# Attention values in two parts of 256 queries, with a pair of maximum matmuls between them

## Chip, cores and metric

One core of one Trainium2 chip. The metric is device microseconds of one execution of the program; the kernel before takes 2699.93 us, the median of 3 runs (2698.06 to 2702.78).

## What is computed

A memory-augmented attention layer and a gated feed-forward layer, each added to its input and layer-normalised. The part that the change touches is the attention over 16 persistent tokens, 1024 memory tokens and the 1024 inputs, with 16 heads of 16 features, for 4 sequences:

```python
scores = einsum('bhnd,bhmd->bhnm', q, k) / sqrt(dh)
scores = where(causal, scores, -1e9)
attn = softmax(scores, axis=-1)
o = einsum('bhnm,bhmd->bhnd', attn, v)
...
out = y[:, NPERSIST + Tt:, :]
```

Only the outputs of the 1024 input tokens are kept, so only their queries are computed, against all keys before them.

## The kernel before, in words

Stages follow one another: a scan over chunks that trains the memory, projections, attention, a mixing stage and the gated feed-forward. Attention runs over 16 units (`unit`, L1095), a unit being 4 heads (`GROUP`) of one sequence. A unit has two halves of 512 queries (`TILE`), and a half runs over blocks of 128 keys: 13 blocks in the first half, 17 in the second, 30 steps b in all. The last four blocks of a half are diagonal: they start at query 0, 128, 256 and 384 (`first`).

The softmax needs each query's largest score. It is found ahead, by separate maximum matmuls (`take_max`, L1037) that put scores of 128 queries by up to 512 keys in one of three PSUM banks (`MAX_BANKS`, in rotation); VectorE reduces each bank to one column, plainly (L1768) or with the causal mask on the diagonal chunk (L1765). The maximum of a whole half goes through three small VectorE operations (L1770 to L1776), is transposed on TensorE (`turn_max`, L1059) and is written into the query stack, so that the score matmuls (`scores`, L1074) give scores with the maximum taken off.

A step b of a unit issues on TensorE, in program order: the scores of block b + 2 in two pairs of matmuls, 64 rows of the array each, one pair for two heads; a pair of maximum matmuls after the second pair of scores; the values of block b (`values`, L1091); and a second pair of maximum matmuls. `max_schedule` deals the 120 maximum matmuls of a unit over three places of each step; place 0 is empty in every step, places 1 and 2 hold a pair each. Their widths differ: most are 512 keys, the first chunk of a query block is 16, 256, 272 or 400. They run ahead: from step 7 on they belong to the next unit. In steps 8 and 23 the transposes come first.

Values multiply the probabilities (128 keys by 512 queries) with v, 32 columns for each of four heads, so that the four heads use four column strips of the array; float32 takes two matmul records for each. ScalarE makes the probabilities (L1427, exponential, one instruction for each pair of heads), and GpSimd clears the part above the diagonal (L856). All engines run their own instructions in order and wait on semaphores: a maximum matmul on `max_taken` (its bank was read), scores on `exp_done`, values on `exp_done` or `cleared`, the exponential on `score_ready` and `pv_done`.

In this text M1, M2 are the maximum matmuls of place 1, M3, M4 those of place 2, S0 and S1 the two pairs of scores, V the values of a step.

Of the kernel before, what the change touches and what calls it, by code (L numbers as in the profile page):

```python
# [23 lines left out]
TILE = 512  # L24
# [6 lines left out]
FAST = 256  # L31
# [5 lines left out]
GROUP = 4  # L37
UNITS = B * HEADS // GROUP
VW = 32
# [134 lines left out]
def exp_blocks(ti):  # L174

    full = 1 + T // P + ti * (TILE // P)
    return [(k, 0, False) for k in range(full)] + [(full + j, P * j, True) for j in range(TILE // P)]


EXP_BLOCKS = [exp_blocks(ti) for ti in range(HALVES)]  # L180
BLOCKS_UNIT = sum(map(len, EXP_BLOCKS))
PAIR = 2
EXP_UNIT = BLOCKS_UNIT * GROUP // PAIR
NP_SLOTS = 6
# [58 lines left out]
def build(nc, xT, WqkvT, param0, PT, WaT, mix_w0, ffw0, cols0, x_tile, out_tile):  # L243
# [15 lines left out]
    with ctx:  # L259
# [29 lines left out]
        v_aug = [sb(f"v_aug{n}", [P, KEY_BLOCKS, GROUP * VW]) for n in range(2)]  # L289
# [69 lines left out]
        probs = sb("probs", [P, NP_SLOTS, PAIR, TILE])  # L359
# [102 lines left out]
        po_ps = ps[:, 7, :]  # L462
# [423 lines left out]
        def _(pe):  # L886
# [76 lines left out]
            for k in range(KD):  # L963
                mm = nc.tensor.matmul(vp_ps, pt[:, k, :], wa[:, k, 2 * D:3 * D], start=k == 0, stop=k == KD - 1)
# [64 lines left out]
            def max_entry(cycle, par, e):  # L1029
                pe.wait_ge(max_taken, MAX_UNIT * cycle + e + 1)  # L1030
                take_max(par, *MAX_CYCLE[e])
# [8 lines left out]
            def slot_free(u, i, last=False):  # L1040

                i -= 2
                if last and i >= 0 and SLOTS[i][:3] == ("turn", 1, 0):
                    i -= 2
                kind, after, x, pair = SLOTS[i]
                of = u + after - (i < 0)
                if kind == "turn":
                    pe.wait_ge(negT_copied, HALVES * of + x + 2)
                else:
                    pe.wait_ge(exp_done, EXP_UNIT * of + 2 * x + pair + 1)  # L1050

            def turn_max(u, ti):

                if u is not None:
                    slot_free(u, SLOT_OF[("turn", ti, None)])
                half = HALVES * (0 if u is None else u + 1 - ti) + ti
                pe.wait_ge(neg_ready, 2 * half + 2)
                for qt in range(TILE // P):
                    mm = nc.tensor.transpose(nt_ps[ti][0:2 * GROUP, qt * P:(qt + 1) * P], neg[:, qt, :, :].rearrange("p h c -> p (h c)"), ident[:, :])  # L1059
                mm.then_inc(negT_ready, 1)  # L1060

            def scores(of, par, b, pair):

                ti, s = BLOCK_LIST[b]
                k, first, _ = EXP_BLOCKS[ti][s]
                if s == 0 and pair == 0:

                    pe.wait_ge(neg_stored[ti], 16 + 16 * N_NEG * (of + 1))
                at = min(first, TILE - FAST)
                for e in range(PAIR):  # L1070
                    rows = slice(HEAD_ROWS * e, HEAD_ROWS * (e + 1))
                    dst = score_ps(b, pair)[:, e, :]
                    q0 = ti * TILE
                    mm = nc.tensor.matmul(dst[:, at:TILE], k_stack[par][rows, pair, k * P:(k + 1) * P],  # L1074
                                          q_stack[par][rows, pair, q0 + at:q0 + TILE], start=True, stop=True)
                mm.then_inc(score_ready, 1)

            def values(u, par, b):

                ti, s = BLOCK_LIST[b]  # L1080
                k, first, diagonal = EXP_BLOCKS[ti][s]

                if diagonal:
                    pe.wait_ge(cleared, CLEARED_UNIT * u + CLEARED[b] + PAIR)
                else:
                    pe.wait_ge(exp_done, EXP_UNIT * u + 2 * b + 2)
                if s == 0:
                    pe.wait_ge(o_copied, HALVES * u + ti + 1)
                for hl in range(GROUP):
                    p_t = probs[:, (2 * b + hl // PAIR) % NP_SLOTS, hl % PAIR, first:TILE]  # L1090
                    mm = nc.tensor.matmul(po_ps[VW * hl:VW * (hl + 1), first:TILE], v_aug[par][:, k, VW * hl:VW * (hl + 1)], p_t,  # L1091
                                          start=s == 0, stop=s == len(EXP_BLOCKS[ti]) - 1)
                mm.then_inc(pv_done, 1)

            def unit(u, v, par, last):  # L1095

                loaded = False

                def maxima(b, place):
                    nonlocal loaded  # L1100
                    for c, e in MAX_PLACES[PLACES * b + place]:
                        if c == 0:
                            max_entry(u, par, e)
                        elif not last:
                            if not loaded:

                                pe.wait_ge(unit_loaded[1 - par], 16 * N_UNIT * (v + 1 + par))
                                loaded = True
                            max_entry(u + 1, 1 - par, e)

                for b in range(BLOCKS_UNIT):
                    if b == TURN_STEP[1]:
                        turn_max(u, 1)
                    if b == TURN_STEP[0] and not last:
                        turn_max(u, 0)
                    for pair in range(GROUP // PAIR):
                        after, x = divmod(b + AHEAD, BLOCKS_UNIT)
                        if not (after and last):
                            slot_free(u, SLOT_OF[("scores", x, pair)], last)
                            scores(u + after, par ^ after, x, pair)  # L1120
                        maxima(b, pair)
                    values(u, par, b)
                    maxima(b, 2)

            pe.sem_inc(negT_ready, 1)
            pe.sem_inc(pv_done, NP_SLOTS // 2)
# [12 lines left out]
            for v in range(UNITS // 2 - 1):  # L1139
                for par in range(2):  # L1140
                    unit(v * 2 + par, v, par, False)
            unit(UNITS - 2, UNITS // 2 - 1, 0, False)
            unit(UNITS - 1, UNITS // 2 - 1, 1, True)


# [891 lines left out]
```

## Time and profile before

| | |
|---|---|
| median of 3 runs | 2699.93 us (2698.06 to 2702.78) |
| profiled execution, its time | 2702.51 us |
| its span | 2700.5 us |
| TensorE busy | 2508.2 us (93%), 14606 matmuls |
| VectorE busy | 1738.1 us (64%) |
| ScalarE busy | 1556.7 us (58%) |
| values, L1091 | 472.2 us busy, 3840 matmuls |
| maximum matmuls, L1037 | 616.8 us busy, 1920 matmuls |
| granted TensorE clock, mean | 0.982 |

Busy time of TensorE counts modelled ends of pipelined matmuls, so 93% does not mean that nothing waits: the weight loads of L1037 show idle time ahead of them. A row of a timeline merges like instructions; its first number is the start of the first, the second the time from that start to the last one's end.

### The profile page before, as it was taken

What the parts mean: (1) busy time and instruction counts of PE and PEld (TensorE: products, weight loads), DVE (VectorE), ACT (ScalarE), POOL (GpSimd) and SP (SyncE); (2) the same over time, 40 slices, a digit from 0 to 9 for tenths busy, and PEclk for the clock granted to TensorE, in tenths of its full rate; (3) what the DMA queues carried; (4) which work ended last, traced back from release to release, by engine and by line L of the source; (5) the groups of instructions that cost most, each with busy time, mean ns of one, the idle gap of its engine ahead of it and who ended that gap; (6) DMA issues with size and microseconds to landing.
All of it is one profiled execution on the core that took longest, in us unless ns stands there. A gap on an engine that the chain in (4) does not pass through costs nothing. (4 is left out here: it accounts for less than half of the span.)

```text
span 2700.5 us, 41447 instructions
## 1 busy us (share of the span) xinstructions
PE 2508.2 (93%) x14606; PEld 1572.5 (58%) x14606; DVE 1738.1 (64%) x3522; ACT 1556.7 (58%) x2211; POOL 206.7 (8%) x302
## 2 busy tenths in 40 slices
PE   7999999999999999999999999998989999999998
PEld 4557864333333333333333333988878888888886
DVE  3556567888888888888888884777752434234342
ACT  3335524666766676676667678675654444344442
POOL 4221000000000000000000013000000000000000
PEclk9999987999999999999999999999999999999999
DMA  4558871110111110111111011211122000000000
GB/s 162 202 208 282 292 269 55 62 37 31 63 62 63 59 62 28 41 63 63 63 59 63 16 53 45 69 54 61 40 103 85 24 24 21 3 23 23 23 16 8
DMA packets 105007, 201.10 MB, mean 74 GB/s; under 512 B 10338, under 2 KB 56674, under 8 KB 96482
## 3 DMA queue, kind: packets, MB, share of 16 engines
q1 hardware_dynamic: 104868, 199.31, 21.0%
q8 instruction: 79, 1.29, 0.2%
q14 instruction: 60, 0.49, 0.1%
HBM read 114.84 MB, written 83.90 MB: 74 GB/s over the span
## 5 line engine op out<-in xcount | busy, mean ns | idle before, releaser
L1427 ACT ACTIVATE probs<-ps 128x1024 f32<-128x1024 f32 (+3 forms) x960 | 847.7, 936 | 336.4 <-PE ps L1074 336.1
L1768 DVE TENSOR_REDUCE cmax<-ps 128x1 f32<-128x512 f32 (+4 forms) x1408 | 726.9, 569 | 140.3 <-PE ps L1037 136.1
L1037 PE MATMUL ps<-k_stack,q_stack 64*128 64x512 f32 (+4 forms) x1920 | 616.8, 450 | 91.2 <-DVE cmax L1765 63.6
L1037 PEld LDWEIGHTS ps<-k_stack,q_stack 64*128 64x128 f32 x1920 | 283.9, 188 | 615.4 <-DVE cmax L1768 399.6
L1091 PE MATMUL ps<-probs,v_aug 128*32 128x512 f32 (+3 forms) x3840 | 472.2, 564 | 0.1
L1765 DVE CUSTOM_DVE_ANT_0 masked<-ps,mask_qk 128x512 bf16<-128x512 f32 x512 | 332.6, 687 | 70.0 <-PE ps L1037 68.5
L1074 PE MATMUL ps<-q_stack,k_stack 64*128 64x512 f32 (+2 forms) x1920 | 327.5, 393 | 14.4 <-ACT neg_row L1417 8.1
L1239 PE MATMUL ps<-a_hi,ffw_rest 128*128 128x512 f32 x640 | 252.0, 394 | 0.3 <-PEq L1266 0.3
L1593 ACT ACTIVATE full<-ps,cols 128x512 f32<-128x512 f32 x128 | 88.3, 690 | 281.5 <-PE ps L1239 281.5
L1239 PE MATMUL ps<-a_lo,ffw_rest 128*128 128x512 f32 x640 | 249.1, 389 | 0.0
L1074 PEld LDWEIGHTS ps<-q_stack,k_stack 64*128 64x128 f32 x1920 | 188.2, 186 | 80.6 <-ACT probs L1427 40.6
L856 POOL TENSOR_SCALAR_AFFINE_SELECT probs<-probs 128x256 f32<-128x256 f32 x256 | 103.4, 410 | 1345.9 <-ACT probs L1427 1343.5
L1239 PE MATMUL ps<-b_hi,ffw_rest 128*128 128x512 f32 x512 | 199.2, 389 | 0.0
L1239 PE MATMUL ps<-b_lo,ffw_rest 128*128 128x512 f32 x512 | 199.2, 389 | 0.0
L1950 DVE TENSOR_TENSOR a_lo<-full,a_hi 128x512 fp32r<-128x512 f32 x64 | 44.3, 692 | 177.5 <-ACT a_hi L1594 177.5
L1950 DVE TENSOR_TENSOR b_lo<-full,b_hi 128x512 fp32r<-128x512 f32 x64 | 44.3, 691 | 157.2 <-ACT b_hi L1594 157.2
L1239 PEld LDWEIGHTS ps<-a_hi,ffw_rest 128*128 128x128 f32 x640 | 120.1, 188 | 27.2 <-issue 2.1
L1239 PEld LDWEIGHTS ps<-a_lo,ffw_rest 128*128 128x128 f32 x640 | 120.1, 188 | 26.5 <-issue 1.7
L1091 PEld LDWEIGHTS ps<-probs,v_aug 128*32 128x32 f32 x3840 | 75.7, 108 | 99.2 <-issue 77.0
L1155 PE MATMUL ps<-k_stack,mix_w_hi 128*128 128x256 f32 x768 | 126.2, 287 | 3.8 <-DVE q_stack L1827 2.8
L1155 PEld LDWEIGHTS ps<-k_stack,mix_w_hi 128*128 128x128 f32 x768 | 106.0, 191 | 7.8 <-DVE q_stack L1827 4.0
L1239 PE MATMUL ps<-x_hi,ffw_first 128*128 128x512 f32 x256 | 103.5, 404 | 7.5 <-issue 7.2
(224 smaller groups left out, 3108.7 us busy)
## 6 DMA issues: line engine op xcount, KB each, us to landing
k_stack<-k_hi SPq DMA_DIRECT2D x32, 544.0 KB
v_aug<-v_aug SPq DMA_DIRECT2D x16, 1088.0 KB
ffw_in<-ffw SPq DMA_DIRECT2D x8, 1408.0 KB, 8.8
ffw_hi<-ffw_hi_st SPq DMA_DIRECT2D x8, 1408.0 KB, 4.8
ffw_lo<-ffw_lo_st SPq DMA_DIRECT2D x8, 1408.0 KB, 5.7
k_stack<-k_lo SPq DMA_DIRECT2D x16, 544.0 KB
v_aug<-vx_st SPq DMA_DIRECT2D x32, 256.0 KB, 3.4
v_aug<-vm_st SPq DMA_DIRECT2D x32, 256.0 KB, 3.8
```

The source lines that it names most:

```text
L856: nc.gpsimd.affine_select(out=p_t, in_=p_t, compare_op=ALU.is_ge, fill=0.0, base=0, pattern=[[0, PAIR], [1, P]], channel_multiplier=-1).th ...
L1037: nc.tensor.matmul(chunk_ps[(ti, m)][:, 0:w], q_stack[par][rows, hl // 2, q0:q0 + P], k_stack[par][rows, hl // 2, first:first + w], start= ...
L1074: mm = nc.tensor.matmul(dst[:, at:TILE], k_stack[par][rows, pair, k * P:(k + 1) * P], q_stack[par][rows, pair, q0 + at:q0 + TILE], start=T ...
L1091: mm = nc.tensor.matmul(po_ps[VW * hl:VW * (hl + 1), first:TILE], v_aug[par][:, k, VW * hl:VW * (hl + 1)], p_t, start=s == 0, stop=s == le ...
L1155: mm = nc.tensor.matmul(ps[:, plan5.bank(slot), 0:SUB], w, x, start=k == 0, stop=k == len(pairs) - 1)
L1239: mm = nc.tensor.matmul(ps[:, plan6.bank(slot), :], w, x, start=k == 0, stop=k == len(pairs) - 1)
L1427: nc.scalar.activation(probs[:, n % NP_SLOTS, :, first:TILE], score_ps(b, pair)[:, :, first:TILE], ACT.Exp, scale=SCALE).then_inc(exp_done, 1)
L1593: nc.scalar.activation(full6[:, m % 2, :], p, ACT.Gelu, scale=scale[:, m:m + 1])
L1765: nc.vector.tensor_tensor_reduce(out=masked[:, hl % 2, 0:w], in0=chunk, in1=mask_qk[:, TILE - w:TILE], scale=1.0, scalar=-3e38, op0=ALU.ad ...
L1768: nc.vector.tensor_reduce(dst, chunk, AX.X, ALU.max).then_inc(max_taken, 1)
L1950: nc.vector.tensor_tensor(dst[1][:, m, :], full6[:, m % 2, :], dst[0][:, m, :].bitcast(F32), ALU.subtract).then_inc(ffn_dve, 1)
```

## The change

In blocks that are not the first of their half and start at query 0, the values go in two parts, queries 0 to 255 and 256 to 511 (`FAST` is 256), all four heads in each. The pair of maximum matmuls of place 2, which came after the values, is issued between the two parts. The increment of `pv_done` stays on the last matmul of the values. In other blocks the order stays as it was. The two parts accumulate into disjoint columns of the same bank, with weights loaded again for the second part.

```diff
--- before.py
+++ after.py
@@ -1075,7 +1075,7 @@
                                           q_stack[par][rows, pair, q0 + at:q0 + TILE], start=True, stop=True)
                 mm.then_inc(score_ready, 1)
 
-            def values(u, par, b):
+            def values(u, par, b, between):
 
                 ti, s = BLOCK_LIST[b]
                 k, first, diagonal = EXP_BLOCKS[ti][s]
@@ -1086,11 +1086,18 @@
                     pe.wait_ge(exp_done, EXP_UNIT * u + 2 * b + 2)
                 if s == 0:
                     pe.wait_ge(o_copied, HALVES * u + ti + 1)
-                for hl in range(GROUP):
-                    p_t = probs[:, (2 * b + hl // PAIR) % NP_SLOTS, hl % PAIR, first:TILE]
-                    mm = nc.tensor.matmul(po_ps[VW * hl:VW * (hl + 1), first:TILE], v_aug[par][:, k, VW * hl:VW * (hl + 1)], p_t,
-                                          start=s == 0, stop=s == len(EXP_BLOCKS[ti]) - 1)
+
+                cuts = [0, FAST, TILE] if s and first == 0 else [first, TILE]
+                for n, (at, upto) in enumerate(zip(cuts, cuts[1:])):
+                    if n:
+                        between()
+                    for hl in range(GROUP):
+                        p_t = probs[:, (2 * b + hl // PAIR) % NP_SLOTS, hl % PAIR, at:upto]
+                        mm = nc.tensor.matmul(po_ps[VW * hl:VW * (hl + 1), at:upto], v_aug[par][:, k, VW * hl:VW * (hl + 1)], p_t,
+                                              start=s == 0, stop=s == len(EXP_BLOCKS[ti]) - 1)
                 mm.then_inc(pv_done, 1)
+                if len(cuts) == 2:
+                    between()
 
             def unit(u, v, par, last):
 
@@ -1119,8 +1126,7 @@
                             slot_free(u, SLOT_OF[("scores", x, pair)], last)
                             scores(u + after, par ^ after, x, pair)
                         maxima(b, pair)
-                    values(u, par, b)
-                    maxima(b, 2)
+                    values(u, par, b, lambda: maxima(b, 2))
 
             pe.sem_inc(negT_ready, 1)
             pe.sem_inc(pv_done, NP_SLOTS // 2)
```

## Rows read from the trace of the kernel before

**Rows 1.** Busy time of each engine, core 0: a full unit and the last unit.
```profile
core 0: us, PE busy (x) PEld busy (x) DVE busy (x) ACT busy (x) POOL busy (x), PEclk, DMA share, GB/s
991.93:1071.08 79.15, 72.91 (x489) 30.67 (x488) 65.99 (x159) 54.73 (x65) 6.44 (x16) 1.00 0.16 54
...
1625.91:1685.83 59.92, 55.04 (x380) 17.86 (x379) 23.72 (x44) 49.50 (x59) 15.02 (x20) 0.97 0.12 39
```

**Rows 2.** Waits of weight loads in 13 units, 516.98 to 1546.00 us: total, times, longest.
```profile
PEld ps L1037 <- DVE cmax L1768: 323.9, 496, 0.8
PEld ps L1037 <- DVE cmax L1765: 156.5, 240, 0.8
```

**Rows 3.** Timeline of VectorE: start, us, instruction, count, idle time before it.
```profile
1001.50 1.29 DVE L1768 TENSOR_REDUCE cmax<-ps 128x1 f32<-128x512 f32 x2 [0.22 <-PE ps L1037]
...
1004.78 3.91 DVE L1768 TENSOR_REDUCE cmax<-ps 128x1 f32<-128x512 f32 x6 [0.54 <-PE ps L1037]
...
1043.09 0.69 DVE L1765 CUSTOM_DVE_ANT_0 masked<-ps,mask_qk 128x512 bf16<-128x512 f32 x1 [0.37 <-PE ps L1037]
...
1044.99 0.52 DVE L1768 TENSOR_REDUCE cmax<-ps 128x1 f32<-128x144 f32 x2
```

**Rows 4.** Timeline of weight loads: M2 after its wait, then the values.
```profile
1002.25 0.18 PEld L1037 LDWEIGHTS ps<-k_stack,q_stack 64*128 64x128 f32 x1 [0.52 <-DVE cmax L1768]
1002.67 0.16 PEld L1091 LDWEIGHTS ps<-probs,v_aug 128*32 128x32 f32 x8 [0.24 <-issue]
```

**Rows 5.** Timeline of TensorE, steps 2 to 4 of a unit.
```profile
999.97 1.07 PE L1091 MATMUL ps<-probs,v_aug 128*32 128x512 f32 x8
1000.97 0.50 PE L1037 MATMUL ps<-k_stack,q_stack 64*128 64x512 f32 x2
1001.31 0.62 PE L1074 MATMUL ps<-q_stack,k_stack 64*128 64x512 f32 x4
1001.77 0.97 PE L1037 MATMUL ps<-k_stack,q_stack 64*128 64x512 f32 x2
1002.67 1.06 PE L1091 MATMUL ps<-probs,v_aug 128*32 128x512 f32 x8
...
1004.36 0.40 PE L1037 MATMUL ps<-k_stack,q_stack 64*128 64x512 f32 x2
1004.68 1.07 PE L1091 MATMUL ps<-probs,v_aug 128*32 128x512 f32 x8
```

**Rows 6.** Timeline of TensorE: values of 256 columns; transposes to the next maximum.
```profile
1021.14 0.64 PE L1091 MATMUL ps<-probs,v_aug 128*32 128x256 f32 x8
1021.71 0.61 PE L1037 MATMUL ps<-k_stack,q_stack 64*128 64x272 f32 x2
...
1051.03 0.60 PE L1059 MATMUL ps<-ident,neg 128*8 128x128 f32 x4
...
1052.63 0.40 PE L1037 MATMUL ps<-k_stack,q_stack 64*128 64x512 f32 x2
```

**Rows 7.** Timeline of ScalarE: the exponentials of one step.
```profile
1004.32 1.94 ACT L1427 ACTIVATE probs<-ps 128x1024 f32<-128x1024 f32 x2 [0.64 <-PE ps L1074]
```

**Rows 8.** Timeline of TensorE, last unit: four scores right behind values.
```profile
1650.50 0.73 PE L1074 MATMUL ps<-q_stack,k_stack 64*128 64x512 f32 x4
```

**Rows 9.** Timeline of TensorE: scores of steps 1, 9, 11, 14, 20, 24, 28, 1.
```profile
993.27 0.62 PE L1074 MATMUL ps<-q_stack,k_stack 64*128 64x512 f32 x4
...
1014.85 0.41 PE L1074 MATMUL ps<-q_stack,k_stack 64*128 64x256 f32 x4
...
1019.78 0.62 PE L1074 MATMUL ps<-q_stack,k_stack 64*128 64x512 f32 x4
...
1026.81 0.63 PE L1074 MATMUL ps<-q_stack,k_stack 64*128 64x512 f32 x4
...
1042.74 0.63 PE L1074 MATMUL ps<-q_stack,k_stack 64*128 64x512 f32 x4
...
1054.29 0.63 PE L1074 MATMUL ps<-q_stack,k_stack 64*128 64x512 f32 x4
...
1064.98 0.63 PE L1074 MATMUL ps<-q_stack,k_stack 64*128 64x512 f32 x4
...
1072.41 0.63 PE L1074 MATMUL ps<-q_stack,k_stack 64*128 64x512 f32 x4
```

## Prediction

> **What bounds the kernel now.** I read the table of stretches first, then the list of waits, then the timelines of TensorE, VectorE and the weight loads over a few steps. The attention stage is 16 units of 30 steps. A full unit takes 79.15 us, in which VectorE is busy 65.99 and ScalarE 54.73 [rows 1]: VectorE, the busiest reader, still idles 13.16 us per unit. TensorE's weight loads of L1037 stood 323.9 + 156.5 us in 13 units waiting for VectorE to read a maximum bank [rows 2], 37 us per unit. So each waits for the other: a loop through both, not a full engine, sets the step.
>
> Call a step's maximum matmuls M1 to M4 (pairs in places 1 and 2), its two pairs of score matmuls S0 and S1, its values V. Before, TensorE issues S0, S1, M1, M2, V, M3, M4. There are three maximum banks, so each M waits until the one three earlier was read: M2 waits for the M3 of the step before, M4 for M1 of its own step. The loop is: M3 read, M2 issued, V, M3, read. Its parts: a bank read to the next M 0.06 (the reduction that began at 1001.50, two in 1.29, ended its first at about 2.19; weights at 1002.25) [rows 3, 4]; M2 to V 0.43 (1002.25 to 1002.67) [rows 4, 5]; V to M3 1.00 (999.97 to 1000.97) [rows 5]; M3 to VectorE's start 0.53 (1000.97 to 1001.50) [rows 3, 5]; one reduction 0.69, and 0.60 from one start to the next [rows 3]. Sum 2.71; the trace has V to V 2.70 (999.97 to 1002.67) [rows 5]. Four reductions back to back would need 4 x 0.60 = 2.40. That difference is VectorE's idle time, and V, whole, stands inside the loop.
>
> **The change, part by part.** In 22 of 30 steps (blocks with s > 0 that start at query 0: 1 to 9 and 14 to 26) the order becomes S0, S1, M1, M2, Va, M3, M4, Vb. Nothing is removed. Added per such step are 8 matmuls and 8 weight loads, and two more turns between the tile shapes of values and of the rest (four for two). No DMA is added and none moved on SP's queue; GpSimd's clears come from the scores as before. The increment that frees probability slots moves to the end of Vb. Its waiter is ScalarE's exponential two blocks on, with the later exponentials queued behind it. Vb is issued before S0 and ends within 0.1 us of S0's start (0.64 busy against 0.57 to the next matmul [rows 6]), while that exponential needs S0's result 0.5 us after: hidden. ScalarE's pair of exponentials takes 1.94 us [rows 7] against every split step's 2.2 us or more, so its cover holds.
>
> *Cost on TensorE.* A 256-column V lasts 0.57 to the next matmul (1021.14 to 1021.71) [rows 6], so two take 1.14 against 1.00: +0.14. The first pair after a V takes 0.34 to the next pair (1000.97 to 1001.31), any other 0.23 (two pairs in 1001.31 to 1001.77) [rows 5]; S0 now is such a first pair. The last unit shows that for scores: four right behind a V in 0.73, against 0.62 elsewhere [rows 5, 8]. And M3, M4 straight from Va to Vb is a sequence that the trace does not have: a pair that is not first takes 0.32 to V (1004.36 to 1004.68) [rows 5], so I take 0.43; bounds 0.32 (weights all hidden) and 0.53 (one more exposed load). In all +0.14 + 0.10 + 0.10 = 0.34 us of TensorE time per split step.
>
> The Trainium skill bears on this: "TensorEngine Tiling (Array Packing)", Tiling Modes, says that changing the tiling mode drains TensorE. It speaks against the change, which adds two switches per split step; taken alone, it would make the whole 0.34 x 22 x 15 = 112 us a loss. The rows agree that a switch costs, but show TensorE standing idle for banks far longer than that.
>
> *The loop moves.* With Va alone between M2 and M3 the old loop shrinks by 0.43 to 2.28 and no longer binds. But M4 now stands before Vb and waits for M1 of its own step: M1 read, M4, Vb, S0, S1, M1 of the next step, read. Its parts: 0.06 + 0.43 + 0.57 + 0.34 + 0.23 + 0.42 (M1, not first after V, to VectorE: 1004.36 to 1004.78 [rows 3, 5]) + 0.69 = 2.74. So a step whose first pair is 512 wide takes 2.74 from S0 to S0, 0.03 more than now. Where the first pair is narrow (16 columns: steps 2, 16, 18; 256 or 272: 22, 24, 26) M1 is read early and M4 does not wait: S0 at 0, S1 0.34, M1 0.57, Va 0.69, M3 1.26, Vb 1.69, S0 at 2.26 for 16 columns, about 2.37 for 272. There the gain is. Now such steps take as long as the others, because V stands in their loop too.
>
> *One unit, in runs* (S0 to S0; the times now are differences of starts [rows 9]; M1's start is at 0.57 unless said):
> Steps 1 to 3, now 8.04 (993.27 to 1001.31 [rows 5, 9]): step 1 follows an unsplit step, where M2 still waits for a late M3 (0.94); 3.13, 2.26, 2.74 = 8.13.
> Steps 4 to 8, now 13.54 (to 1014.85): step 4 has its narrow pair second, which used to shorten the loop and now does little: 2.52. Steps 5, 6: 2.74 each. Step 7 has a narrow first pair, but the row maximum and its negatives precede it on VectorE (1043.09 to 1044.99 is 1.90 against two reductions' 1.20, so 0.7 late [rows 3]): 2.74. Step 8 has the transposes ahead of it, with M1 at 1.60 (1051.03 to 1052.63 [rows 6]), and a narrow last pair: 3.61. Sum 14.35.
> Steps 9, 10, now 4.93 (to 1019.78): narrow scores, M1 at 0.33: 2.50; unsplit step 10 finds the M3 before it already read: 0.33 + 0.24 + 0.78 (384 columns, between 0.57 and 1.00) + 0.34 = 1.69. Sum 4.19.
> Steps 11 to 13 are unsplit, with VectorE nearly full: unchanged.
> Steps 14 to 19, now 15.93 (1026.81 to 1042.74): 3.09 (as step 1), 2.74, 2.26, 2.74, 2.26, 2.74 = 15.83.
> Steps 20 to 23, now 11.55 (to 1054.29): 2.74 (as 7), 2.74, 2.36, 3.77 (transposes: 1.60 + 2.17) = 11.61.
> Steps 24 to 27, now 10.69 (to 1064.98): 2.38, 2.61 (scores of 384 columns), 2.17 (of 256), 1.78 (as 10) = 8.94.
> Steps 28, 29, 0, now 7.43 (to 1072.41): VectorE nearly full: 7.32.
> Differences: +0.09 + 0.81 - 0.74 - 0.10 + 0.06 - 1.75 - 0.11 = -1.74 us per unit. Fifteen units: -26.1. The last unit has no maxima after step 6 and then runs at ScalarE's pace (49.50 of 59.92 busy [rows 1]): only the losses of steps 1 to 6, about +0.6. In all -25.5 us. The profiled execution took 2702.51 us (span 2700.5 and 2.0 around it), so 2677.0; it lies 2.6 over the median of 2699.93, on whose scale the forecast is 2674.4.
>
> **Rivals.** *Slower, the switches cost more.* Both added turns stand inside the new loop, so each hundredth of a microsecond more per split step is 22 x 15 = 330 hundredths, 3.3 us. From 0.08 us per split step over my terms the gain is gone; with one exposed weight load of 0.1 at each of the two turns the unit is -1.74 + 4.4 = +2.7, 40 us in all: 2740. For it: M3, M4 between two V was never seen. Against: each turn singly is in rows [rows 5, 6, 8].
> *Slower, the narrow steps do not gain.* If M4 waits there as well (VectorE late from the step before), the six narrow steps take 2.74 (2.50 for 26): 2.5 us per unit back, +0.8 net, 12 us: 2712. Against: VectorE ends the step before at about 0.7 after S0, M1's 16 columns arrive at 0.8.
> *No change.* Half of either: within 5 us.
> *Faster than forecast.* If S0's weights load under Vb and M3, M4 go at 0.32, the loop is 2.64 and a split step 0.1 to 0.2 shorter: 22 x 0.1 x 15 = 33 us more, 2641. If M4's wait vanished too, VectorE or TensorE would bound all steps, near 2.46: another 40 us. Against: the row of the last unit for S0 [rows 8], and the bank rotation.
>
> **How the numbers follow.** Forecast 2674.4, chance 0.55; faster than that 0.17; no change 0.09; narrow steps fail 0.07; switches 0.12. A measurement of this kernel tells about 0.2% (5.4 us) from no change. Faster 0.72, within 0.09, slower 0.19. The likeliest case alone spans 2655 to 2690 (0.05 us on a split step is 16 us). The range, 2640 to 2716, leaves out most of the switch rival above it and the second faster one below it.
>
> **What would show it.** In the changed trace: a step with 512-wide first pair 2.74 from S0 to S0, a 16-wide one 2.26; VectorE idle per unit 11.4 in place of 13.2; the long waits of L1037 for VectorE before M4, between Va and Vb, in place of M2; S0 directly after Vb 0.34 to S1; M3 to Vb 0.43 where M4 does not wait. A unit of 79 us or more, or M3 to Vb over 0.5, makes the prediction wrong; a unit under 76 makes the loop through M4 wrong.

## The result, and the profile after

The changed kernel takes 2680.72 us (median of 4 runs, 2679.89 to 2682.53) against 2699.53 for the kernel before, beside which it ran: 0.9928 of its time, 95% interval 0.9916 to 0.9940, 18.8 us less. Forecast were 25.5 less. The profiled execution took 2679.89 us, its span 2677.8.

A full unit and the last unit, busy time of each engine, as in [rows 1]:

```profile
980.71:1058.67 77.96, 76.46 (x668) 33.63 (x666) 66.09 (x158) 54.71 (x64) 6.40 (x16) 1.00 0.16 55
1603.84:1662.94 59.10, 55.38 (x556) 23.07 (x555) 23.69 (x44) 49.36 (x59) 15.81 (x20) 1.00 0.13 40
```

A unit went from 79.15 to 77.96 us, 1.19 less, and 15 of them make 17.8 of the 18.8 us (from step 1 of the first unit to step 1 of the last, 1188.4 and 1170.5 us in the two traces). VectorE does the same work (66.09 busy for 65.99); its idle time fell from 13.16 to 11.87. The last unit took 59.1 us for 59.9; the section on the prediction says why.

What weight loads waited for, in 13 units (508.64 to 1522 us), answering to [rows 2]; total, times, longest:

```profile
PEld ps L1096 <- issue: 156.0, 584, 0.4
PEld ps L1037 <- DVE cmax L1774: 125.1, 285, 0.8
PEld ps L1037 <- issue: 77.5, 195, 0.4
PEld ps L1074 <- issue: 64.6, 169, 0.4
PEld ps L1074 <- ACT probs L1433: 54.3, 132, 0.5
PEld ps L1037 <- DVE cmax L1771: 28.5, 78, 0.6
```

The wait for VectorE's reading of a bank is a third of what it was: 125.1 + 28.5 for 323.9 + 156.5 us. In its place stands "issue", time that waits for nothing the profile names, ahead of values, maxima and scores: it sits at the turns between values and the rest, which are now four to a step.

The timeline of TensorE from step 2 to the start of step 5, answering to [rows 5]:

```profile
984.42 0.17 PE L1037 MATMUL ps<-k_stack,q_stack 64*128 64x16 f32 x2
984.52 0.64 PE L1096 MATMUL ps<-probs,v_aug 128*32 128x256 f32 x8
985.09 0.50 PE L1037 MATMUL ps<-k_stack,q_stack 64*128 64x512 f32 x2
985.52 0.64 PE L1096 MATMUL ps<-probs,v_aug 128*32 128x256 f32 x8
986.09 0.78 PE L1074 MATMUL ps<-q_stack,k_stack 64*128 64x512 f32 x4
986.71 0.40 PE L1037 MATMUL ps<-k_stack,q_stack 64*128 64x512 f32 x2
987.04 0.64 PE L1096 MATMUL ps<-probs,v_aug 128*32 128x256 f32 x8
987.61 0.78 PE L1037 MATMUL ps<-k_stack,q_stack 64*128 64x512 f32 x2
988.32 0.64 PE L1096 MATMUL ps<-probs,v_aug 128*32 128x256 f32 x8
988.89 0.73 PE L1074 MATMUL ps<-q_stack,k_stack 64*128 64x512 f32 x4
989.46 0.39 PE L1037 MATMUL ps<-k_stack,q_stack 64*128 64x512 f32 x2
...
991.57 0.73 PE L1074 MATMUL ps<-q_stack,k_stack 64*128 64x512 f32 x4
```

Step 2 is narrow: M3 and M4 go as a pair at 985.09, Vb 0.43 later (985.52), no wait. Step 3 is wide, which means that its first pair of maxima has 512 columns: its M3 and M4 spread over 0.78, since M4 waits for VectorE's reading of M1, and Vb follows only at 988.32. Va to M3 is 0.57 in both. VectorE over the same time, answering to [rows 3]:

```profile
985.63 1.29 DVE L1774 TENSOR_REDUCE cmax<-ps 128x1 f32<-128x512 f32 x2 [0.71 <-PE ps L1037]
987.14 2.48 DVE L1774 TENSOR_REDUCE cmax<-ps 128x1 f32<-128x512 f32 x4 [0.23 <-PE ps L1037]
990.04 0.69 DVE L1771 CUSTOM_DVE_ANT_0 masked<-ps,mask_qk 128x512 bf16<-128x512 f32 x1 [0.41 <-PE ps L1037]
...
990.66 0.69 DVE L1771 CUSTOM_DVE_ANT_0 masked<-ps,mask_qk 128x512 bf16<-128x512 f32 x1
```

In step 3 M1 is issued at 986.71 and read from 987.14, 0.43 after. In step 4 M1 is issued at 989.46 and read from 990.04, 0.58 after: there the reduction is a masked one. That 0.15 is the larger part of what the forecast had not seen (the experiments find its cause).

The step lengths below are times between the first score matmuls (or transposes) of consecutive steps, the median over 13 units of each trace:

| step | kind | before | forecast | after |
|---|---|---|---|---|
| 1, 14 | wide, after an unsplit step | 2.70, 2.65 | 3.13, 3.09 | 3.14, 3.09 |
| 2, 16, 18 | 16 columns first | 2.64 | 2.26 | 2.24 |
| 3, 17, 19 | wide, after one of these | 2.70 | 2.74 | 2.80 |
| 4 | wide masked first, 16 columns last | 2.50 | 2.52 | 2.68 |
| 5, 6, 15, 21 | wide | 2.21, 2.70, 2.59, 2.70 | 2.74 | 2.74 |
| 7, 20 | 144 columns first | 3.04, 2.75 | 2.74 | 2.72, 2.71 |
| 8 | transposes, masked first | 3.09 | 3.61 | 3.76 |
| 9, 25 | wide, scores of 256 or 384 columns | 2.38, 2.70 | 2.50, 2.61 | 2.51, 2.63 |
| 10, 27 | unsplit, after a split step | 2.54, 2.48 | 1.69, 1.78 | 1.68, 1.79 |
| 22, 24, 26 | 256 or 272 first | 2.84, 2.76, 2.75 | 2.36, 2.38, 2.17 | 2.35, 2.40, 2.16 |
| 23 | transposes | 3.27 | 3.77 | 3.77 |
| 28 | unsplit | 2.39 | part of 7.32 | 2.39 |

Steps 11 to 13, 29 and 0 stayed as they were. So the wide steps and the two with transposes did not make the gain: together they lost 3.4 us per unit. The six narrow ones (rows 2 and 22) gained 2.6, the unsplit steps behind split ones (10, 27) 1.6, steps 7 and 20 0.4.

### The profile page after: what moved, and what is told of

Same layout as the page of the kernel before. It is cut to its first block and busy times, and to the rows that moved or that the text cites. A ratio compares the mean times of both kernels' runs of the same rounds, so it can differ in the third digit from the quotient of the medians.

```text
span 2677.8 us, 47079 instructions
## 1 busy us (share of the span) xinstructions
PE 2558.7 (96%) x17422; PEld 1621.9 (61%) x17422; DVE 1739.6 (65%) x3522; ACT 1555.6 (58%) x2211; POOL 206.2 (8%) x302
## 5 line engine op out<-in xcount | busy, mean ns | idle before, releaser
L1774 DVE TENSOR_REDUCE cmax<-ps 128x1 f32<-128x512 f32 (+4 forms) x1408 | 735.2, 570 | 157.1 <-PE ps L1037 150.1
L1037 PE MATMUL ps<-k_stack,q_stack 64*128 64x512 f32 (+4 forms) x1920 | 566.5, 433 | 19.2 <-DVE cmax L1771 8.3
L1096 PE MATMUL ps<-probs,v_aug 128*32 128x256 f32 (+2 forms) x6656 | 542.9, 400 | 0.1
L1037 PEld LDWEIGHTS ps<-k_stack,q_stack 64*128 64x128 f32 x1920 | 273.0, 189 | 328.4 <-DVE cmax L1774 165.2
L1074 PE MATMUL ps<-q_stack,k_stack 64*128 64x512 f32 (+2 forms) x1920 | 356.7, 427 | 14.7 <-ACT neg_row L1423 7.9
L1074 PEld LDWEIGHTS ps<-q_stack,k_stack 64*128 64x128 f32 x1920 | 169.1, 185 | 188.7 <-ACT probs L1433 83.3
L1096 PEld LDWEIGHTS ps<-probs,v_aug 128*32 128x32 f32 x6656 | 132.7, 108 | 205.6 <-issue 186.9
```

The lines of the kernel that those rows point to most:

```text
L1037: nc.tensor.matmul(chunk_ps[(ti, m)][:, 0:w], q_stack[par][rows, hl // 2, q0:q0 + P], k_stack[par][rows, hl // 2, first:first + w], start= ...
L1096: mm = nc.tensor.matmul(po_ps[VW * hl:VW * (hl + 1), at:upto], v_aug[par][:, k, VW * hl:VW * (hl + 1)], p_t, start=s == 0, stop=s == len(E ...
L1774: nc.vector.tensor_reduce(dst, chunk, AX.X, ALU.max).then_inc(max_taken, 1)
```

## The experiments

The theory is the one of the prediction: a wide step is as long as a loop through the three maximum banks, before through M3, M2 and the whole V, after through M1, M4 and Vb. The rivals: TensorE's own issue with its turns sets the steps, or VectorE's total work does.

**Where the values are cut.** Two kernels move the cut and keep the number of matmuls, columns and turns.

```diff
-                cuts = [0, FAST, TILE] if s and first == 0 else [first, TILE]
+                cuts = [0, TILE - P, TILE] if s and first == 0 else [first, TILE]
```

> The changed kernel with the cut at query 384 in place of 256: Va 384 columns, Vb 128. Loop theory (M1 read, M4, Vb, S0, S1, M1 of the next step): Vb takes 0.36 in place of 0.57, so the 16 split steps whose first pair is not read early go from 2.74 to about 2.53, where the old loop with Va of 384 columns (0.06 + 0.43 + 0.78 + 0.53 + 0.69 = 2.49) is next; narrow steps stay at 2.24 to 2.4. About 3.2 us per unit, 48 us: 2633 (2620 to 2650). Rival (the gain of the change came from TensorE's turns and pieces, not from the loop): the same columns, matmuls and turns, so the time of the changed kernel, 2681 within 5.

Measured: 2666.15 us, 0.9880 of before (0.9863 to 0.9896), 14.6 under the changed kernel. For the cut at 128 (`P` in place of `TILE - P`):

> The changed kernel with the cut at query 128: Va 128 columns, Vb 384. Loop theory: Vb takes 0.78 in place of 0.57, the wide split steps go to about 2.95, narrow ones stay near 2.3: 16 x 0.21 = 3.4 us per unit, 50 us more than the changed kernel: 2731 (2715 to 2740), slower than the kernel before. Rival (turns and pieces alone): 2681 within 5.

Measured: 2733.95 us, 1.0133 (1.0116 to 1.0150). Both move, in opposite directions, so the rival of turns and pieces falls. At 128 the wide steps 5, 6 and 15 took 2.95, as worked out. At 384 steps 3, 5, 6 and 15 took 2.53, also as worked out, but the time missed its range by 16 us, because narrow steps became longer: 16 and 18 took 2.36 and 2.39 for 2.24, step 26 took 2.53 for 2.16, steps 7 and 20 took 2.90 for 2.72 and 2.71. TensorE with the cut at 384, step 2:

```profile
977.71 0.49 PE L1037 MATMUL ps<-k_stack,q_stack 64*128 64x512 f32 x2
978.13 0.43 PE L1096 MATMUL ps<-probs,v_aug 128*32 128x128 f32 x8
978.49 0.73 PE L1074 MATMUL ps<-q_stack,k_stack 64*128 64x512 f32 x4
979.06 0.36 PE L1037 MATMUL ps<-k_stack,q_stack 64*128 64x16 f32 x2
979.35 0.85 PE L1096 MATMUL ps<-probs,v_aug 128*32 128x384 f32 x8
```

Two matmuls of 16 columns spread over 0.36 here, 0.17 in the changed kernel (984.42 above), and the values start 0.29 after the first of them and not 0.10. M2 waits for the M3 of the step before (977.71), which VectorE reads from 978.39:

```profile
978.39 0.69 DVE L1771 CUSTOM_DVE_ANT_0 masked<-ps,mask_qk 128x512 bf16<-128x512 f32 x1
979.00 0.09 DVE L1771 DVE_READ_ACCUMULATOR2_ANT cmax<- 128x1 f32 x1
```

So it is free at 979.09 (979.00 + 0.09). With the longer Va the old loop is back in these steps, and it holds a masked reduction.

**The split alone, and the maxima alone.** First the two parts one behind the other, with M3 and M4 after both:

```diff
-                    if n:
-                        between()
...
-                if len(cuts) == 2:
-                    between()
+                between()
```

> The values in two parts of 256 as in the changed kernel, but both maximum matmuls of place 2 after the second part, as before. Loop theory: the old loop (M3 read, M2, V, M3) holds, with V longer by 0.14: 22 steps x 0.14 x 15 units = 46 us over the kernel before, 2745 (2730 to 2750); two parts one behind the other without a turn between them may cost less than 0.14, down to no change from before. Rival (smaller values matmuls let weights or maxima through sooner by themselves): part of the gain stays, 2681 to 2695.

Measured: 2703.93 us, 1.0018 (1.0008 to 1.0027): 4.8 us over before, and a unit of 79.23 us for 79.14. The order makes the gain, the pieces make none. And the forecast had put a cost in the wrong place:

```profile
1002.11 1.07 PE L1094 MATMUL ps<-probs,v_aug 128*32 128x256 f32 x16
1003.11 0.28 PE L1037 MATMUL ps<-k_stack,q_stack 64*128 64x16 f32 x2
```

Sixteen matmuls of 256 columns take 1.00 to the next matmul, as eight of 512 do in [rows 5]. The 0.14 that two parts seemed to cost is no cost of parts; it is one of turns. Then the values whole, with all four maximum matmuls ahead of them (`between()` before the loop over the parts, one part):

> Values whole, and in the 22 steps all four maximum matmuls ahead of them. Loop theory: M4 waits for M1 of its own step with the whole V behind it: 0.06 + 0.43 + 1.00 + 0.34 + 0.23 + 0.42 + 0.69 = 3.17 us per wide step, 0.43 over the changed kernel in 16 steps, and 0.2 less in the 6 narrow ones: about 85 us more than the changed kernel, 2765 (2740 to 2785). Rival (what counts is that M3 and M4 are issued earlier, so VectorE has work during V): at or below the changed kernel, 2681 or less.

Measured: 2801.65 us, 1.0382 (1.0365 to 1.0400). Steps 4, 5, 6 and 15 took 3.10, 3.16, 3.16 and 3.17, the loop with the whole V in it. The time is 37 over the number given and 17 over its range: the narrow steps were to become shorter and became longer (2.47 for 2.24 in step 16), while steps 7 and 20, counted as wide, stayed at 2.73 and 2.70. That M3 and M4 come early is worth nothing by itself: M4 waits for M1.

**Which reduction stands in the loop.** Half the columns of one reduction, eleven times a unit for M1 and ten times for M3 (the texts below count ten for both); the other half of these scores is left out of the maximum:

```diff
-                        nc.vector.tensor_reduce(dst, chunk, AX.X, ALU.max).then_inc(max_taken, 1)
+                        nc.vector.tensor_reduce(dst, chunk[:, 0:TILE // 2] if n in first_of(1) and w == TILE and at >= FIRST_KEY else chunk, AX.X, ALU.max).then_inc(max_taken, 1)
```

Here `first_of(1)` is the set of M1s of split steps, `first_of(2)` that of M3s.

> The changed kernel, with the reduction of M1 over half of its 512 columns where M1 is a plain 512-wide chunk in a split step (10 reductions per unit; half of the scores of these chunks are left out of the maximum). Loop theory: M1's reduction (0.69, about 0.43 for half) stands in the loop that sets these steps, so each is shorter by about 0.26: 9 to 10 x 0.26 x 15 = 35 us, 2646 (2640 to 2655). Rival A (TensorE's own issue sets the steps): no change, 2681 within 4. Rival B (VectorE's total work sets them): 35 us here and as much for M3.

> The changed kernel, with the reduction of M3 in place of M1 over half of its 512 columns (10 plain 512-wide chunks per unit in split steps; half of their scores are left out of the maximum). Loop theory: M3's reduction stood in the loop of the kernel before and stands in none that binds now: no change, 2681 (2674 to 2684). Rival A (TensorE's own issue): no change either. Rival B (VectorE's total work): 35 us less, 2646.

Measured: M1 halved 2650.48 us, 0.9816 (0.9800 to 0.9833); M3 halved 2682.03 us, 0.9930 (0.9911 to 0.9946), the changed kernel's own ratio. Nearly the same work taken off VectorE is worth 30 us in one place and nothing in the other. Steps 5, 6 and 15 went from 2.74 to 2.47 with M1. The ten M3s stand in steps 2, 3, 5, 7, 16, 18, 20, 22, 24 and 26, mostly narrow ones; steps 3 and 5, in which both were tried, took 2.53 and 2.47 with M1 halved, 2.80 and 2.75 with M3 halved. The reductions took, over 900 us with M1 halved (busy, mean ns, idle before):

```profile
L1781 DVE TENSOR_REDUCE cmax<-ps 128x1 f32<-128x512 f32 x532 | 345.5, 684 | 47.8 <-PE ps L1044 47.3
L1781 DVE TENSOR_REDUCE cmax<-ps 128x1 f32<-128x256 f32 x129 | 54.7, 424 | 58.2 <-PE ps L1044 57.1
```

0.684 - 0.424 = 0.26 us, and the steps lost 0.27. Both rivals fall: TensorE's issue would have given no change twice, VectorE's work a gain twice.

**The masked reduction's late start.** An increment of `diagonal_seen`, for which nothing waits, stands between the wait and the reduction:

```diff
                     if diagonal:
-                        dve.sem_inc(diagonal_seen, 1)
```

> The changed kernel without VectorE's increment of a semaphore that nobody waits for, ahead of each masked reduction (512 of them). In steps 4 and 8 the masked reduction of M1 began 0.58 us after M1's matmul, a plain one 0.42 after. If the increment between the wait and the reduction makes that, steps 4 and 8 take 0.15 less each, 2.53 and 3.61: 4.5 us in all, 2676. If the masked reduction itself starts later, nothing moves: 2681 within 2, steps 4 and 8 at 2.68 and 3.76.

Measured: 2675.46 us, 0.9906 (0.9889 to 0.9922), 5.3 under the changed kernel. Step 4 took 2.53, step 8 took 3.62, and step 28 went from 2.39 to 2.24. M1 of step 4 and its reduction in that kernel:

```profile
987.78 0.39 PE L1037 MATMUL ps<-k_stack,q_stack 64*128 64x512 f32 x2
```

VectorE of the same kernel:

```profile
988.20 0.69 DVE L1770 CUSTOM_DVE_ANT_0 masked<-ps,mask_qk 128x512 bf16<-128x512 f32 x1 [0.25 <-PE ps L1037]
...
988.82 0.69 DVE L1770 CUSTOM_DVE_ANT_0 masked<-ps,mask_qk 128x512 bf16<-128x512 f32 x1
```

0.42 from one to the other, as for a plain reduction. The increment makes the delay, not the masked operation. The trace of the changed kernel shows how: there the wait stands on the increment, a record of its own (EVENT_SEMAPHORE, 21 ns, 512 of them). In step 4 it begins at 989.89, 0.43 after M1, and the reduction 0.15 behind it; without the increment the wait stands on the reduction itself. On a busy VectorE it costs nothing: the second masked reduction starts 0.62 behind the first in both kernels. If that is so, the kernel before must gain more from the same line, since there its loop held M3, which is masked far more often:

> The kernel before, values whole, without the increment ahead of the masked reductions. Loop theory: there M3 is in the loop, and in nine or ten steps of a unit (1, 6, 9, 15, 17, 19, 21, 23, 25) M3 is a masked reduction that starts on an idle VectorE; each such loop is 0.15 shorter: 9.5 x 0.15 x 15 = 21 us, 2678 (2672 to 2684), as much as the change itself brought. If the increment only delays where M1 is masked, as in the changed kernel's steps 4 and 8: within 5 of 2699.

Measured: 2676.07 us, 0.9911 (0.9895 to 0.9928), 23.9 us less than before, with a unit of 77.58. One line, an increment that nobody waits for, cost more than the whole reordering gained (23.9 for 18.8 us).

**ScalarE behind the narrow steps.** Steps 3, 17 and 19 took 2.80 and not 2.74; the four score matmuls of step 3 spread over 0.78 (986.09 above), those of step 4 over 0.73. Here the second exponential of the steps before them leaves out the last 128 queries:

```diff
+                    upto = TILE - P if pair and b in (4, 18, 20) else TILE
-                    nc.scalar.activation(probs[:, n % NP_SLOTS, :, first:TILE], score_ps(b, pair)[:, :, first:TILE],
+                    nc.scalar.activation(probs[:, n % NP_SLOTS, :, first:upto], score_ps(b, pair)[:, :, first:upto],
```

> The changed kernel with the second exponential of steps 2, 16 and 18 (blocks 4, 18, 20) over 384 of 512 queries (the last 128 keep what the slot held before). Theory: steps 3, 17 and 19 took 2.80 and not 2.74, because in the narrow step ahead ScalarE ends its second exponential late and S1 waits for the score slot. The exponential is about 0.2 shorter, so steps 3, 17, 19 go to 2.74 and no other step moves; 0.18 us per unit, 2.7 in all, read from the step lengths and not from the time. If S1's delay has another cause, they stay at 2.80.

Measured, one execution of 2678.68 us: steps 3, 17 and 19 took 2.74, 2.73 and 2.74, the others stayed (2: 2.25, 4: 2.68, 20: 2.71). The second exponential of a narrow step did hold S1.

**Together.** The cut at 384 without the increment:

> Cut at 384 and no increment. With the cut at 384 the narrow steps became longer (2.36 to 2.53 for 2.24, 2.90 for 2.72 in steps 7 and 20). Loop theory: there M2 waits again for a masked M3 of the step before, read late; without the increment it is read 0.15 earlier, and the steps 2, 7, 10, 16, 18, 20, 22, 24, 26 lose 0.1 to 0.15 each, 4, 8 and 28 lose 0.15: about 1.6 us per unit, 24 us under the cut at 384 alone: 2642 (2635 to 2650). If the two only add what each gave to the changed kernel (14.6 and 5.3 us): 2661.

Measured: 2646.19 us, 0.9801 (0.9784 to 0.9817). More than the two gains added: most of the steps that the cut at 384 had lengthened are back (16 and 18 at 2.24, 7 at 2.75, 20 at 2.72), so it was the late masked reading that held them. Steps 26 (2.39 for 2.16) and 10 (1.88 for 1.68) are back in part, step 27 (2.04 for 1.79) is not. Then the first block of each half split too, with `start=s == 0 and n == 0`:

> As the last, and the first block of each half (steps 0 and 13) split as well, its accumulation begun by the first part alone. Loop theory: steps 0 and 13 keep about 2.9 and 2.8, as their M2 still waits for the unsplit step before, but steps 1 and 14 no longer begin behind a late M3: 2.53 in place of 2.9 each: 0.75 us per unit, 11 us under the last: 2631. If ScalarE's copy of the output before the first values bounds steps 0 and 13: no change, 2642.

Measured: 2640.49 us, 0.9787 (0.9768 to 0.9805). The interval overlaps the last one, and the unit is the same, 75.16 for 75.19 (sums of the steps' medians): no gain that can be told. Steps 1 and 14 did lose 0.41 and 0.40, but step 7 took 3.05 for 2.75, and steps 0 and 13 took 3.14 and 2.97 for 2.91 and 2.74. For step 7 the trace names what is late (waits of weight loads, 500 to 1450 us):

```profile
PEld ps L1037 <- DMA v_aug<-v_aug: 12.1, 13, 2.3
```

That is the load of the next unit's keys and values, whose first maximum matmul stands in step 7. The kernel without this last split already waited for it, 7.9 us in 10 waits over the same stretch, and its step 7 took 2.73 to 4.20, here 2.73 to 5.56; in the changed kernel it was 0.4 us in one wait. So the load seems to begin to bind step 7 as the units get shorter; no run moved it, and that is not shown. What holds steps 0 and 13 was not tried.

## Why the prediction came out as it did

The loop as the bound of the kernel before, its move to M1, M4 and Vb, the wide step of 2.74, the narrow step of 2.26 and both kinds of steps next to unsplit ones are shown, by the step lengths, by both cuts and by the halved reductions. Va to M3 0.57, M3 to Vb 0.43 where M4 does not wait, and S0 to S1 0.34 (four in 0.73 at 988.89, as [rows 8]) are in the timeline after. The 0.43 had no row before: it was taken between two bounds, and that it hit exactly is in part luck.

The 0.14 that I booked on the second part of the values vanishes where the parts follow each other without a turn (1.00 us for sixteen matmuls of 256 columns), so all 0.34 us are the price of two more turns. The rule of the Trainium skill that a change of tiling mode drains TensorE ("TensorEngine Tiling (Array Packing)", Tiling Modes) agrees with this trace: it names the change of mode, not that of tile, and the pieces that keep the mode cost nothing.

The size missed: 1.19 us per unit for 1.74. Three terms make up the 0.55.
- *M1 to VectorE's start, 0.42*: taken from a plain reduction and used for masked ones. Behind the increment it is 0.58. Steps 4 and 8: 0.31 us per unit. Step 28, which the increment kept at 2.39 and which takes 2.24 without it, lies in the run of 28, 29 and 0, where 0.11 was forecast and nothing came: 0.12.
- *"ScalarE's cover holds"*: it does not in the step behind a narrow one. The pair of exponentials takes 1.94 us of a 2.24 us step, but it starts only when S0's result is there (984.39 against S0 at 983.84, in step 2 of the trace after), and S1 of the next step waits for its end: 0.06 in each of steps 3, 17 and 19, 0.18 in all. (The exponential that waits for a step's values is that of three blocks on, not two; it is the one whose scores come next, so that this wait is hidden stands.)
- The other steps together are 0.06 better than forecast.

The rivals are out: the turns cost what the rows gave, narrow steps gained in full, and S0 behind Vb does take 0.34.

For the last unit a loss of 0.6 us was forecast, and it became 0.8 shorter. Its steps 1 to 6 did lose (0.86 us from their lengths), but step 13 took 2.48 us for 3.24. That is the clock and not the change: in the trace of before, TensorE waits for ScalarE's exponentials, and from 1655.44 us, for some 4 us, its granted clock is 0.59, near the lower of its two levels (1.2 for 2.4 GHz); in the trace after it is 1.00 over the whole unit. Other runs show both with either order. With the order of before, the split alone has 1.00 over the last unit and takes 58.97 us; with the changed order, the halved M3 has 0.97 and takes 60.22, its step 13 3.35. At the same clock the changed order is 0.1 (59.10 for 58.97) to 0.3 us (60.22 for 59.92) longer: a loss, smaller than forecast. What lets the clock fall in some executions stays open.

## What to carry to other kernels

Where several engines idle in turn, look for the loop through the buffers that are reused, and add up its parts. Moving half of a long piece out of one loop puts the other half into the next: here the wide steps gained nothing, and the gain lay in steps that the new loop does not hold. Before paying for a reorder, look at every instruction between a wait and the work it guards; here an increment without a reader cost more than the reorder gained, and it hid half of what the better cut brings (384 for 256: 14.6 us with it, 29.3 without). A reduction is worth shortening only where it stands in the loop: try it by halving one and then the other.

## What the runs showed of the hardware

A semaphore increment on VectorE between its wait and the masked reduction delayed the start by 0.15 us (0.58 for 0.42 from the matmul's start) when VectorE stood idle, and by nothing when it was busy (0.62 from one masked reduction to the next, with and without). Values cut into twice as many matmuls cost nothing to the next matmul while the tile shape stays (1.00 us for sixteen of 256 as for eight of 512). Leaving that shape and coming back once more cost 0.34 us in this kernel, the sum of three pieces: 0.14 behind the values, 0.10 in the first pair of scores, 0.10 ahead of the second part.
